# Chosen rows gathered by a one-hot stationary in pairs on half of TensorE's columns, then turned by products with two stacked identities

### Which function is being tuned?

```python
def _L0_ffn_ref(x, W_r, b_r, W1, b1, W2, b2, position_ids, cache_position):
    ...
    weights = jnp.einsum('bsd,do->bso', x, W_r).squeeze(-1) + b_r
    topk_vals, topk_idx = jax.lax.top_k(weights, K)            # K = 64 of 1024 rows
    threshold = topk_vals[:, -1]
    sel_mask = weights > threshold[:, None]
    xg = jnp.take_along_axis(x, topk_idx[..., None], axis=1)   # 64 rows of 256
    h = jax.nn.gelu(jnp.einsum('bkd,df->bkf', xg, W1) + b1)
    blk = jnp.einsum('bkf,fd->bkd', h, W2) + b2
    gate = (topk_vals > threshold[:, None]).astype(x.dtype)
    wg = jnp.take_along_axis(weights, topk_idx, axis=1)
    vals = blk * (wg * gate)[..., None]
    processed = jnp.zeros_like(x).at[bidx, topk_idx].add(vals)
    return processed + x * (~sel_mask)[..., None].astype(x.dtype)
x = x + _L0_ffn_ref(_layernorm(x, axis=-1), ...)
```

### Which lines change?

The gather has its operands exchanged. The stationary is now the tile's `onehot` (64 columns) and the moving one the whole width of `xn` (256 columns). Each product so fills 64 rows of PSUM, and two neighbouring tiles go to the two halves: even tiles add up in rows 0 to 63, odd ones in rows 64 to 127 (`ps_rows`, in the bank that the second half of the turned places uses later). What comes out is not turned and is split in two sums. ScalarE copies it to `xg_rows`. Two products then take half the columns of `xg_rows` as stationary each and as moving one `two_idents`, which is two 64x64 identities on top of each other: this turns the block and adds its two halves. From there ScalarE copies to `xgT` as before. `two_idents` is made once by GpSimd, at the start of the first layer, as the sum of the two column halves of the identity. Three semaphores of VectorE become one with counts. Line numbers of the changed kernel are a few higher.

The core of the diff:

```diff
--- before.py
+++ after.py
@@ -46,6 +46,8 @@
+        self.two_idents = sb("two_idents", [P, CAPACITY])
+        self.two_idents_ready = ctx.enter_context(nc.semaphore("two_idents_ready"))
...
@@ -958,6 +960,8 @@
             pool.wait_ge(biases_cleared, CLEARED + 2)
+            pool.wait_ge(ident_in, 16)
+            nc.gpsimd.tensor_tensor(m.two_idents[:, :], m.ident[:, 0:CAPACITY], m.ident[:, CAPACITY:P], ALU.add).then_inc(m.two_idents_ready, 1)
             pool.wait_ge(rope_in[0], ROPE_TABLES * 16)
...
-        ps_h, ps_hT, ps_out, ps_scat = banks[0:2], banks[2:4], banks[0:4], banks[4:6]
+        ps_h, ps_hT, ps_out, ps_scat, ps_rows = banks[0:2], banks[2:4], banks[0:4], banks[4:6], banks[5][:, 0:D]
...
-            nc.vector.tensor_reduce(count[:, :], router.counts[:, :, :], AX.X, ALU.add).then_inc(counted, 1)
-            dve.wait_ge(counted, 1)
+            nc.vector.tensor_reduce(count[:, :], router.counts[:, :, :], AX.X, ALU.add).then_inc(places_step, 1)
+            dve.wait_ge(places_step, 1)
...
-            nc.vector.scalar_tensor_tensor(slot[:, :], ps_pos, 1.0, chosen[:, :], ALU.add, ALU.mult).then_inc(slot_ready, 1)
-            dve.wait_ge(slot_ready, 1)
+            nc.vector.scalar_tensor_tensor(slot[:, :], ps_pos, 1.0, chosen[:, :], ALU.add, ALU.mult).then_inc(places_step, 1)
+            dve.wait_ge(places_step, 3)
...
@@ -1370,7 +1373,9 @@
             act.wait_ge(gathered, 1)
-            nc.scalar.activation(xgT[:, :, :].rearrange("p k s -> p (k s)"), ps_xgT, ACT.Copy).then_inc(xgT_ready, 1)
+            nc.scalar.activation(xg_rows[:, :], ps_rows, ACT.Copy).then_inc(rows_and_xgT_ready, 1)
+            act.wait_ge(gathered, 2)
+            nc.scalar.activation(xgT[:, :, :].rearrange("p k s -> p (k s)"), ps_xgT, ACT.Copy).then_inc(rows_and_xgT_ready, 1)
             act.wait_ge(scat_turned, 1)
...
@@ -1415,13 +1420,18 @@
             pe.wait_ge(onehot_ready, 1)
-            for k in range(DK):
-                for t in range(T):
-                    last = nc.tensor.matmul(ps_xgT[:, k * CAPACITY:(k + 1) * CAPACITY], m.xn[:, t, k * P:(k + 1) * P], onehot[:, t, :],
-                                            start=t == 0, stop=t == T - 1)
+            for t in range(0, T, 2):
+                for i, rows in enumerate(GROUPS):
+                    last = nc.tensor.matmul(ps_rows[rows, :], onehot[:, t + i, :], m.xn[:, t + i, :], start=t == 0, stop=t == T - 2)
             last.then_inc(gathered, 1)
             turn_places(0)
-            pe.wait_ge(xgT_ready, 1)
+            pe.wait_ge(m.two_idents_ready, 1)
+            pe.wait_ge(rows_and_xgT_ready, 1)
+            for k in range(DK):
+                last = nc.tensor.matmul(ps_xgT[:, k * CAPACITY:(k + 1) * CAPACITY], xg_rows[:, k * P:(k + 1) * P], m.two_idents[:, :],
+                                        start=True, stop=True)
+            last.then_inc(gathered, 1)
+            pe.wait_ge(rows_and_xgT_ready, 2)
             for n in range(2):
```

More of the change, by code:

```diff
@@ L1234, in __init__ @@
         self.onehot = sb("onehot", [P, T, CAPACITY])
+        self.xg_rows = sb("xg_rows", [P, D])
         self.xgT = sb("xgT", [P, DK, CAPACITY])
@@ L1257, in select_ffn @@
         count, chosen, passed, slot, onehot = places.count, places.chosen, places.passed, places.slot, places.onehot
-        xgT, xg_weight, scatT, table_scrap = places.xgT, places.xg_weight, places.scatT, places.table_scrap
+        xg_rows, xgT, xg_weight, scatT, table_scrap = places.xg_rows, places.xgT, places.xg_weight, places.scatT, places.table_scrap
         h, hT = sb("h", [P, 2, DFF // 4]), sb("hT", [P, 2, DFF // 4])
@@ L1271, in select_ffn @@
         ADDS = T // TILES_A_BANK
-        counted = sem("counted")
+        places_step = sem("places_step")
         chosen_ready = sem("chosen_ready")
-        passed_ready = sem("passed_ready")
         pos_ready = sem("pos_ready")
-        slot_ready = sem("slot_ready")
         onehot_ready = sem("onehot_ready")
         gathered = sem("gathered")
-        xgT_ready = sem("xgT_ready")
+        rows_and_xgT_ready = sem("rows_and_xgT_ready")
         scat_turned = sem("scat_turned")
@@ L1319, in _ @@
             dve.wait_ge(router.sums_in, len(router.ahead))
-            nc.vector.tensor_reduce(count[:, :], router.counts[:, :, :], AX.X, ALU.add).then_inc(counted, 1)
-            dve.wait_ge(counted, 1)
+            nc.vector.tensor_reduce(count[:, :], router.counts[:, :, :], AX.X, ALU.add).then_inc(places_step, 1)
+            dve.wait_ge(places_step, 1)
             nc.vector.tensor_scalar(chosen[:, :], count[:, :], CAPACITY - 0.5, None, ALU.is_lt).then_inc(chosen_ready, 1)
-            nc.vector.tensor_scalar(passed[:, :], count[:, :], CAPACITY - 0.5, None, ALU.is_ge).then_inc(passed_ready, 1)
+            nc.vector.tensor_scalar(passed[:, :], count[:, :], CAPACITY - 0.5, None, ALU.is_ge).then_inc(places_step, 1)
             dve.wait_ge(chosen_ready, 1)
             dve.wait_ge(pos_ready, 1)
-            nc.vector.scalar_tensor_tensor(slot[:, :], ps_pos, 1.0, chosen[:, :], ALU.add, ALU.mult).then_inc(slot_ready, 1)
-            dve.wait_ge(slot_ready, 1)
+            nc.vector.scalar_tensor_tensor(slot[:, :], ps_pos, 1.0, chosen[:, :], ALU.add, ALU.mult).then_inc(places_step, 1)
+            dve.wait_ge(places_step, 3)
             nc.vector.tensor_tensor(onehot[:, :, :], m.slot_no[:, :].unsqueeze(1).to_broadcast([P, T, CAPACITY]),
@@ L1332, in _ @@
                                     ALU.is_equal).then_inc(onehot_ready, 1)
-            dve.wait_ge(passed_ready, 1)
+            dve.wait_ge(places_step, 2)
             dve.wait_ge(router.normed, len(router.arrivals))
```

### What does the profiler show before the change?

The page is one execution under the profiler, slowest core; times in us unless marked ns, Lnnn a source line. Parts: engine busy times, 40 slices in busy tenths (PEclk is TensorE's granted clock), DMA queues, the critical chain, the costliest instruction groups (busy, mean ns, idle before and its releaser), DMA issues.

```text
span 374.4 us, 6495 instructions; the slowest of 8 cores (373.6 to 374.4 us)
## 1 busy us (share of the span) xinstructions
PE 361.2 (96%) x2169; PEld 276.5 (74%) x2169; DVE 272.0 (73%) x659; ACT 222.9 (60%) x485; POOL 207.6 (55%) x213
## 2 busy tenths in 40 slices
PE   7999999999999999999999999998999999989996
PEld 7886877778778868878777677777666777666675
DVE  3796797678768578679668888776756857871963
ACT  1797757376656466656475573634247597882443
POOL 3367576556765465566566776772157668750600
PEclk9999999999999999999999999999999999999999
DMA  7970102017020010000000000073000000000001
GB/s 184 287 253 4 56 3 70 2 18 250 20 70 2 0 58 0 2 2 0 2 0 2 1 1 3 1 202 109 0 0 3 0 3 0 0 2 0 3 0 58
DMA packets 9382, 15.59 MB, mean 42 GB/s; under 512 B 2563, under 2 KB 6276, under 8 KB 9222
## 3 DMA queue, kind: packets, MB, share of 16 engines
q1 hardware_dynamic: 8806, 14.92, 13.4%
q10 hardware_dynamic: 544, 0.26, 0.2%
HBM read 14.65 MB, written 0.52 MB: 41 GB/s over the span
## 4 chain that ended last, share of the span: by engine, by line
PE 76%; DVE 12%; ACT 5%; issue 3%; DMA 1%; POOL 1%; SPq 0%; DVEq 0%; POOLq 0%; ACTq 0%
PE proj L998 16%; PE ps_w L1109 12%; PE ps_o L1070 7%; PE ps_s L1049 7%; PE ps_o L1064 7%; PE ps_u L1083 5%; PE ps_y_c L2098 3%; DVE part_max_c L1793 2%; PE ps_b_c L2075 2%; PE ps_f_c L2013 2%; DVE qT L588 1%; ACT probs_hi_c L1949 1%; DMA x_sb<-in_x 1%; PE ps_f_c L2034 1%; ACT probs_c L1947 1%
## 5 line engine op out<-in xcount | busy, mean ns | idle before, releaser
L916 POOL TENSOR_TENSOR swapped<-swapped,sin_sb 128x512 f32<-128x512 f32 x40 | 53.2, 1335 | 36.8 <-ACT swapped L792 36.8
L940 POOL TENSOR_TENSOR v_dec_lo<-v_dec,v_dec_hi 128x512 fp32r<-128x512 f32 x28 | 36.2, 1294 | 37.4 <-ACT v_dec_hi L827 37.1
L998 PE MATMUL proj<-xnT_hi,wkq_hi 128*128 128x512 f32 x74 | 43.2, 584 | 0.1
L930 POOL TENSOR_TENSOR q_dec<-qT,outer_sb 128x512 f32<-128x512 f32 x28 | 40.9, 1462 | 4.1 <-DVE qT L588 2.5
L1906 POOL TENSOR_TENSOR probs_lo_c<-probs_c,probs_hi_c 128x512 fp32r<-128x512 f32 (+3 forms) x34 | 33.0, 995 | 9.5 <-ACT probs_hi_c L1949 9.2
L791 ACT ACTIVATE swapped<-proj 64x512 f32<-64x512 f32 x37 | 22.0, 595 | 25.8 <-PE proj L998 25.7
L836 ACT ACTIVATE oT_hi<-ps_o 128x512 fp32r<-128x512 f32 x28 | 16.6, 594 | 32.2 <-PE ps_o L1070 32.2
L816 ACT ACTIVATE v_dec<-v_rows,vdecay_sb 128x128 f32<-128x128 f32 x112 | 35.6, 389 | 0.3
L588 DVE TENSOR_TENSOR qT<-qT,swapped 128x512 f32<-128x512 f32 x32 | 32.5, 1036 | 1.5 <-POOL swapped L916 1.4
L1049 PE MATMUL ps_s<-qT,kT 128*128 128x512 f32 x64 | 33.3, 602 | 0.3 <-DVE qT L588 0.2
L630 DVE TENSOR_TENSOR oT_lo<-ps_o,oT_hi 128x512 fp32r<-128x512 f32 x28 | 19.3, 689 | 18.9 <-ACT oT_hi L836 18.8
(11 more groups left out here) (326 smaller groups left out, 965.6 us busy)
## 6 DMA issues: line engine op xcount, KB each, us to landing
raw_wo<-in_wo SPq DMA_DIRECT2D x4, 512.0 KB, 3.8
w<-in_w SPq DMA_DIRECT2D x2, 1024.0 KB
raw_kq<-in_wkq SPq DMA_DIRECT2D x3, 640.0 KB, 3.8
x_sb<-in_x SPq DMA_DIRECT2D x4, 256.0 KB, 5.8
rope_c<-in_a_rope SPq DMA_DIRECT2D x1, 1024.0 KB, 7.1
decay_sb<-in_decay SPq DMA_DIRECT2D x1, 768.0 KB, 10.9
outer_sb<-in_outer SPq DMA_DIRECT2D x1, 768.0 KB, 10.0
sel_in_c<-in_a_sel SPq DMA_DIRECT2D x1, 768.0 KB, 6.8
```

Source lines behind the costliest of these rows:

```text
L916: nc.gpsimd.tensor_tensor(swapped[:, r % NSWAP, :], swapped[:, r % NSWAP, :], sin[:, f * HALF:(f + 1) * HALF], ALU.mult)\
L930: nc.gpsimd.tensor_tensor(q_dec[:, s % 2, :, :], qT[:, f, :, i * P:(i + 1) * P], outer[:, g * GROUP:(g + 1) * GROUP, :], ALU.mult).then_in ...
L940: nc.gpsimd.tensor_tensor(v_dec_lo[:, n % 2, :], v_dec[:, n % 2, :], v_dec_hi[:, n % 2, :].bitcast(F32), ALU.subtract)\
L998: last = nc.tensor.matmul(dst, lhs(k, a), rhs(k, b), start=i == 0, stop=i == len(PRODUCTS) - 1)
```

### How fast was the old version?

| | us |
|---|---|
| median of three runs | 378.27 |
| profiled execution | 376.11 |
| its span on core 0, the slowest | 374.4 |
| spans of the eight cores | 373.6 to 374.4 |
| TensorE busy | 361.2 (96%) |
| weight loads busy | 276.5 (74%) |
| VectorE busy | 272.0 (73%) |
| ScalarE busy | 222.9 (60%) |
| GpSimd busy | 207.6 (55%) |

### Did it help?

New time over old: 0.9962, so close to no change.

The changed kernel took 377.79 us (median of 19 runs, 376.79 to 378.74), the kernel before in the same session 379.28 us (19 runs, 378.06 to 380.77). The ratio is 0.9962, with a 95% interval of 0.9952 to 0.9973: 1.4 us, or 0.38%, faster. That is within the 0.5% that the prediction called no change, and inside its range, but it is twice the 0.72 us that it forecast, and it is the 1.44 us of its first rival.

What follows compares the result with a forecast made beforehand. TensorE, 76% of the chain of waits, was taken as the bound. Stage b: gather 1.84 us less, 1.12 added, so 0.72 saved; stage a on core 0: 0.0. Forecast 377.5 us, own range 377.1 to 378.6, eight in ten 376.3 to 379.1.

Steps and rivals of the forecast that it cites:

- Rival 1: Both stages, at 246 and 360 us, pay 0.72 us each: 1.44 us saved, 376.8 us in the runs; chance 0.36.
- Stage a, core 0: ... Saved: 0.0: Stage at 246 us: VectorE's late small weight still holds the copy of hT, so core 0 gains 0.0, at most 0.1.
- core 0 still sets the time, and 0.72 us is what the kernel gains: Whole span: core 0 at 373.7 us still ends behind core 1 at 372.2, so the kernel gains 0.72 us.
- the fold: VectorE's work on small weights in stage a (L1633, L1634), ending at 252.80 on core 0, holds the copy of hT.
- the core that ends last is the one that asks for it last: Stage a, argument against rival 1: positions free the small weight's load, so the latest core issues it last; wait 1.93 us.
- Stage b: Last stage, at 360 us: gather 1.84 us less, copy, hand-overs and turning 1.12 more, so 0.72 saved.
- Hand-over to them: From the end of ScalarE's copy to TensorE's turning products: 0.05 us, taken from xgT's end to L1429.
- Rival 2: Gather, both stages: pairs don't run beside each other, 0.78 us lost in each, 379.8 us in the runs; chance 0.04.
- Rival 3: TensorE, both stages: new gaps make the granted clock fall to 1.2 GHz, giving 381.5 us; chance 0.05.

Runs made afterwards that it cites:

- the moved wait: Changed kernel with TensorE's wait for the stacked identities moved ahead of the positions; profiled once, no ratio: `chosen` to w1 5.34 us against 5.33.
- column halves: Changed kernel with the gather made in two column halves, the first copied while the second is gathered; ratio to the kernel before 0.9950.

### Why the prediction came out as it did

**The step that failed: "Stage a, core 0: ... Saved: 0.0", and with it "core 0 still sets the time, and 0.72 us is what the kernel gains".** The forecast read one execution of one core and took it for the core that ends last in every one. In the changed kernel's profile stage a saved 0.78 us on every core. The cores that ended last were 4 and 5; they had a lower clock behind them, in the first 100 us, and the fold lengthened the stage of neither. The mechanism that the forecast feared is real: it cost core 5 0.5 to 0.6 us in three other profiles. But it was met on 3 cores of 40, and when it was moved out of the way, the time didn't change beyond its interval. The argument "the core that ends last is the one that asks for it last" is not borne out: the core that was held had come to stage a the latest in one of those three profiles only, and there another core ended last.

**Stage b: right in kind, 10% high in size.** Forecast 0.72 us, measured 0.65. Gather 1.95, as read from L1448. Copy 0.38, as forecast. Turning products 0.63, forecast 0.66. Hand-over to them 0.15 where 0.05 was taken from the earlier trace rows: this one has two waits, and the moved wait shows 0.06 for one alone. The added path was (3.51 - 1.95) - (4.15 - 3.79) = 1.20 us where the forecast had 1.12.

**Stage a: a term that was missing.** In the rows of core 4 above the gather starts 248.11 - 247.79 = 0.32 us after the product with the picks (L1419, the former L1414), and 248.11 - 247.26 = 0.85 after the one-hot. On core 0 of the kernel before that product began at 245.45 and the gather 0.52 behind it, 1.05 behind the one-hot:

```profile
245.97 3.79 PE L1420 MATMUL bank_a<-onehot,xn 128*128 128x64 f32 x32
```

That is 0.20 us gained that no term of the sum had. The width of the stationary is only a part of it. The kernel without pairs has the narrow stationary too, but all on the half of the columns that the product with the picks uses, and there the gather starts 0.43 us behind that product:

```profile
244.65 0.59 PE L1419 MATMUL bank_a<-b,pick 128*64 128x256 f32 x2
...
245.08 3.62 PE L1425 MATMUL bank_a<-xn,onehot 128*64 128x256 f32 x16
```

So of the 0.20 us some 0.09 come with the narrow stationary, and some 0.11 with the pairs, which use the other half too. In stage b the product with the picks has half the columns and is over sooner. There the wide gather of the kernel before starts 360.19 - 359.88 = 0.31 us behind it, and the new gather 0.31 too:

```profile
359.88 0.38 PE L1414 MATMUL bank_b<-b,pick 128*64 128x128 f32 x2
```

So stage b had nothing to gain there. The new gather of stage a is 2.01 us long, 0.06 more than in b. With both, 0.65 + 0.20 - 0.06 = 0.79 us, and 0.78 is what stage a saved.

**Rival 2, the pairs don't overlap,** was priced too low: 0.78 us lost per stage was forecast, 0.93 and 1.04 measured when the pairs were taken away, as a record alone takes 0.217 us and not 0.204, and turning costs 1.20 and not 1.12. With the pairs the gather takes 1.95 us, with weight loads of both halves over all rows. In column halves the loads are closer still: 32 of 0.137 us each, on two halves, in 1.97 us of gather, so that on each half they follow each other about every 0.11 us, which is less than one lasts:

```profile
358.58 1.75 PEld L1428 LDWEIGHTS bank_b<-xn,onehot 128*64 128x64 f32 x32
```

The rule of the Trainium skill ("TensorE: Matmul & The Clock Gate", Part 3, "The mechanism"), by which loads overlap running products only in other row groups, would have made the gather 3.84 us. The trace disagrees with it.

**Rival 3, the clock,** didn't come: 1.00 in both stages in the rows of core 4 above.

**Rival 1** had the amount, 1.44 us against 1.44 measured, partly by two errors that cancel: 0.65 + 0.78, where it added 0.72 twice. It was given 0.36, the forecast 0.50. That the measured 377.79 us lies inside the forecast's own range (377.1 to 378.6) is luck: the kernel before took 379.28 us in that session and not 378.27, and 0.9962 of 378.27 would be 376.8, outside it. Run once more, beside the kernel before, the time fell by 0.25%, 0.9 us, so between the forecast and rival 1; the mean span, 1.27 us, and the stages, 1.42 us, stand nearer to rival 1.

### What carries over to other kernels?

Where one operand is one-hot and narrow, make it the stationary and fill both halves of TensorE's columns; the rows above say what it saves (1.84 us of 3.79) and what turning the result back costs (1.20, or (3.13 - 1.97) - (4.15 - 3.79) = 0.80 if the copy of the first half runs beside the gather of the second). Without the pairs it is a loss of 1 us a stage. Before a wait seen on the slowest core is taken as a cover that will eat a gain, look at the same rows on the other cores: a wait for a load that shows on one of eight is that core's draw in that execution. Price the start of the changed products too: what stood ahead of the gather held it for 0.20 us in one stage and not in the other. With gains under 1 us read the stage's own length in the trace and the mean span of all cores; the time of the slowest core can hide a real 0.7 us behind one core that started late or stored late.

### What did the runs show that was not expected?

- From the copy's end to the product's start it was 0.15 us where the product has two waits and 0.06 where it has one, and the wait cost 0.08 us where it was put earlier on the same path.
- A gather of 128 columns per product in pairs is as fast as one of 256: 1.97 against 1.95 us, so records of 128 columns follow each other every 0.055 us.
- The stages are the same on eight cores to 0.01 us where the fold doesn't hold one, and the stretch between them (`vals_lo` of a to `chosen` of b) is 102.7 us on every core of every profile. The rest of a span isn't: the part ahead of stage a spreads by 0.7 to 2.4 us between the cores of one execution, and the tail behind the first output add ranges from 3.9 to 6.6 us. In 11 of 13 profiles the core that ended last was the one that came to stage a last, or within 0.02 us of it; a late store decided one, the fold one.
